# The second normalisation moved into the last slots of the local-attention layers, the router product into the capped attention

### What does this kernel compute?

```python
x = L0_attn_x
xn = _layernorm(x, axis=-1)
x = x + _L0_attn_ref(xn, ...) + _L0_ffn_ref(xn, ...)   # causal attention; six layers of windowed attention and gated FFN
xn = _layernorm(x, axis=-1)
x = x + _L1_attn_ref(xn, ...) + _L1_ffn_ref(xn, ...)   # capped attention; router with 16 experts, top 4
```

### What does the change do?

The block `second_norm` is gone. Its work is cut into four chunks of 256 tokens, and each chunk's steps stand by name in the slots 47 to 50 of the windowed layers, in strings `TAIL` that take the place of EVEN and ODD there. On VectorE: `Na` adds `xaT` to `branchT`, `Nc` adds the transposed sum to `m.x`, `Ns` makes the statistics, `No` adds the chunk to the own tokens, `Ne` scales, `Nh` adds the transposed chunk to the own columns (now in the second quarter of `m.xnT`). On TensorE: `Nb` transposes the sum into `b_psA`, `Nf` the scaled tiles into `b_psB`. ScalarE's `Ng` writes them, times the norm weights, over `branchT`, which the projections then read in place of `m.xrT`. GpSimd's `Np` is the power.

The plain layer norm of the own tokens, its transposes, the router product and the sigmoid become steps of the capped attention. They use two PSUM banks of the scores' second buffer, so the second group of scores waits for them. The weights of the capped attention load into memory that is free by then: `c_wqkv` into `w_raw` at the start of the last layer, the rest over `rot_base` after the last windows' copies. Only the experts' weights are loaded at the start of the capped attention. The barrier between second norm and capped attention is gone with the block, and so is ScalarE's table load at the end of slot 49.

```diff
+                if place == 0 and layer == LAYERS - 1:
+                    sp.wait_ge(w_split, START + 3 * LAYERS)
+                    sp.dma_start(m.c_w, d["c_wqkv"]).then_inc(m.c_w_in, 16)
...
+            sp.wait_ge(table_done, tile(TILES))
+            for place, name in ((m.norm_w, "c_norm_w"), (m.share, "share"), (m.c_gamma, "c_gamma"), (m.c_wo, "c_wo"),
+                                (m.router_w, "router_w")):
+                sp.dma_start(place, d[name]).then_inc(m.small_in, 16)
+            sp.dma_start(m.r_bias, d["router_bias"].partition_broadcast(P)).then_inc(m.small_in, 16)
+            sp.wait_ge(m.c_w_in, 16)
+            sp.wait_ge(m.small_in, 6 * 16)
...
+            def late_sum(c):
+                pe.wait_ge(n_sum, c + 1)
...
+                if c >= 2:
+                    pe.wait_ge(n_x, c - 1)
+                for j in range(TF):
+                    last = nc.tensor.transpose(psA[:, c % 2 * BANK + j * P:c % 2 * BANK + (j + 1) * P],
+                                               m.branchT[:, c * FCH + j * P:c * FCH + (j + 1) * P], m.ident[:, :])
+                last.then_inc(n_xps, 1)
+            def late_normal(c):
+                pe.wait_ge(n_xr, c + 1)
+                if c >= 2:
+                    pe.wait_ge(n_xrT, c - 1)
+                for j in range(TF):
+                    last = nc.tensor.transpose(psB[:, c % 2 * BANK + j * P:c % 2 * BANK + (j + 1) * P],
+                                               normal_tiles(c)[:, j, :], m.ident[:, :])
+                last.then_inc(n_rps, 1)
...
+            def late_out(c):
+                act.wait_ge(n_rps, c + 1)
+                act.wait_ge(m.small_in, 6 * 16)
+                nc.scalar.activation(m.branchT[:, late(c)], psB[:, c % 2 * BANK:c % 2 * BANK + FCH], ACT.Copy,
+                                     scale=m.norm_w).then_inc(n_xrT, 1)
+            TAIL = {0: "shift F norm Ng0 B Ng1", 1: "G0 Ng2 G1 G2", 2: "Ng3"}
...
+            def late_statistics(c):
+                for j in range(TF):
+                    last = nc.vector.bn_stats(late_stats[:, j, :], m.x[:, TF * c + j, :])
+                late_chain.link(last)
+                for j in range(TF):
+                    last = nc.vector.bn_aggr(late_mv[:, c, j, :], late_stats[:, j, :])
+                late_chain.link(last)
+                late_chain.link(nc.vector.tensor_scalar(least[:, c, 0, :], late_mv[:, c, :, 1], LN_EPS, None, ALU.add))
+                nc.vector.scalar_tensor_tensor(out=least[:, c, 1, :], in0=least[:, c, 0, :], scalar=RMS_EPS,
+                                               in1=late_mv[:, c, :, 1], op0=ALU.mult, op1=ALU.add).then_inc(n_least, 1)
+            def late_own(c):
...
+                if c == 0:
+                    dve.wait_ge(m.small_in, 6 * 16)
+                    late_chain.link(nc.vector.tensor_scalar(own_x, part, m.share[:, 0:1], None, ALU.mult))
...
+            TAIL = {-1: "w Na0 sums o0 U0 Na1 o1 U1 Nc0 Ns0 U2 No0", 0: "w Y Na2 Nc1 Ns1 moments Ne0 Ne1 Nc2 Ns2 No1 No2 Nh0 Ne2",
+                    1: "U0 Nh1 U1 U2 Nh2", 2: "Y Na3 Nc3 Ns3 No3 Ne3 Nh3"}
...
+            def late_pow(c):
+                pool.wait_ge(n_least, c + 1)
+                nc.gpsimd.tensor_tensor(late_scale[:, c, :], least[:, c, 1, :], m.minus_half[:, 0:TF], ALU.pow).then_inc(n_pow, 1)
...
+                if i == 1:
+                    pe.wait_ge(n_ready, 1)
+                    pe.wait_ge(score_done, 1)
...
+                if (g, step) == (1, "k0"):
+                    own_transposes()
+                if (g, step) == (0, "v1"):
+                    logits()
...
+                if (g, step) == (1, "k1"):
+                    own_normalise()
+                if (g, step) == (0, "T0"):
+                    scores_out()
...
+                if (g, step) == (0, "norms"):
+                    own_statistics()
+                if (g, step) == (0, "tq"):
+                    own_columns()
+                if (g, step) == (0, "route"):
+                    dve.wait_ge(score_done, 1)
...
-            second_norm(nc, m, d)
             capped_attention(nc, m, d)
```

More of the change, by code:

```diff
@@ L17 @@
 from contextlib import ExitStack
+import itertools
 import numpy as np
@@ L956, in down @@
                 last.then_inc(tr_ps, 1)
-            def slot(a):
-                for name in turns.steps(a):
+            def late_sum(c):
+                pe.wait_ge(n_sum, c + 1)
+                pe.wait_ge(sq_done, START + 2 * TILES)
+                pe.wait_ge(rot_done, START + 2 * TILES)
+                if c >= 2:
[12 more added lines that the diff above has]
+                last.then_inc(n_rps, 1)
+            TAIL = {-1: "G0 p0 p1 G1 a0 Nb0 U0 G2 a1 Nb1 o0 o1 U1 U2 w", 0: "Y F Nf0 Nf1 Nb2 B", 1: "G0 Nf2 G1 U0 G2 U1 U2",
+                    2: "Y Nb3 Nf3"}
+            def slot(a):
+                for name in TAIL.get(a - TILES, " ".join(turns.steps(a))).split():
+                    if name[0] == "N":
+                        (late_sum if name[1] == "b" else late_normal)(int(name[2]))
+                        continue
+                    if name not in turns.steps(a):
+                        continue
                     kind, g = name[0], int(name[1:] or 0)
@@ new lines, in late_normalise, with late_columns @@
+            def late_normalise(c):
+                dve.wait_ge(n_pow, c + 1)
+                if c >= 2:
+                    dve.wait_ge(n_rps, c - 1)
+                for j in range(TF):
+                    last = nc.vector.tensor_scalar(normal_tiles(c)[:, j, :], m.x[:, TF * c + j, :], late_mv[:, c, j, 0:1],
+                                                   late_scale[:, c, j:j + 1], ALU.subtract, ALU.mult)
+                last.then_inc(n_xr, 1)
+            def late_columns(c):
+                dve.wait_ge(n_xrT, c + 1)
+                own_columns, part = m.xnT[:, OWN:2 * OWN], m.branchT[:, late(c)]
+                if c == 0:
+                    late_chain.link(nc.vector.tensor_scalar(own_columns, part, m.share[:, 0:1], None, ALU.mult))
+                else:
+                    late_chain.link(nc.vector.scalar_tensor_tensor(out=own_columns, in0=part, scalar=m.share[:, c:c + 1],
+                                                                   in1=own_columns, op0=ALU.mult, op1=ALU.add))
```

245 lines of the change are left out of this document (113 added, 132 removed).

### Where does the old version spend its time?

The page is one execution under the profiler, slowest core; times in us unless marked ns, Lnnn a source line. Parts: engine busy times, 40 slices in busy tenths (PEclk is TensorE's granted clock), DMA queues, the critical chain, the costliest instruction groups (busy, mean ns, idle before and its releaser), DMA issues. The chain is left out here.

```text
span 1406.8 us, 33829 instructions; the slowest of 8 cores (1399.3 to 1406.8 us)
## 1 busy us (share of the span) xinstructions
PE 1282.1 (91%) x12884; PEld 984.5 (70%) x12884; DVE 1057.7 (75%) x1761; ACT 1088.4 (77%) x2096; POOL 821.0 (58%) x821
## 2 busy tenths in 40 slices
PE   3799999998599999999999999999999999479987
PEld 1555656564378788878887888788878887367867
DVE  3576666664688888888888888888888886458885
ACT  4788898885378888888888888888888887259984
POOL 3244444444967666667666667666666663147653
PEclk9899999999799999999999999999999999679998
DMA  4000000000722243234323432343233221310000
GB/s 137 6 7 8 8 9 8 3 3 2 167 61 62 62 106 76 62 77 107 76 65 75 109 81 62 80 112 77 67 74 71 62 62 32 117 45 1 2 1 4
DMA packets 214702, 79.05 MB, mean 56 GB/s; under 512 B 206736, under 2 KB 211088, under 8 KB 213392
## 3 DMA queue, kind: packets, MB, share of 16 engines
q1 hardware_dynamic: 214544, 76.90, 22.2%
HBM read 26.40 MB, written 0.13 MB: 19 GB/s over the span
## 5 line engine op out<-in xcount | busy, mean ns | idle before, releaser
L1291 POOL TENSOR_TENSOR b_t<-b_t 128x1024 f32<-128x1024 f32 x96 | 227.6, 2371 | 209.5 <-DVE b_t L1166 209.5
L541 POOL TENSOR_TENSOR a_prob<-a_prob,a_scale 128x1024 f32<-128x1024 f32 (+2 forms) x96 | 139.0, 1468 | 183.5 <-DVE a_scale L613 107.2
L1322 POOL TENSOR_TENSOR b_hat<-b_t,b_rn 128x1024 f32<-128x1024 f32 x96 | 180.8, 1905 | 3.8
L875 PE MATMUL b_psC<-ident,b_hat 128*128 128x128 f32 x768 | 115.3, 279 | 17.7 <-DVE b_hid L1230 6.6
L1019 ACT ACTIVATE b_KT<-b_psC 64x512 f32<-64x512 f32 x192 | 113.2, 590 | 21.8 <-PE b_psC L875 20.4
L585 DVE TENSOR_REDUCE a_nmax<-a_psS 128x2 f32<-128x1024 f32 (+2 forms) x96 | 91.2, 956 | 47.8 <-PE a_psS L397 38.8
L1004 ACT ACTIVATE b_probT<-b_psC 128x512 f32<-128x512 f32 x192 | 111.3, 593 | 13.1 <-PE b_psC L875 12.5
L875 PE MATMUL b_psC<-ident,b_prob 128*128 128x128 f32 x768 | 115.4, 278 | 5.0 <-ACT b_hid L1082 3.7
L488 ACT ACTIVATE a_prob<-a_psS,a_nmax 128x512 f32<-128x512 f32 (+2 forms) x192 | 110.2, 585 | 12.0 <-DVE a_nmax L585 11.2
L875 PEld LDWEIGHTS b_psC<-ident,b_hat 128*128 128x128 f32 x768 | 89.2, 142 | 39.5 <-issue 23.4
L875 PEld LDWEIGHTS b_psC<-ident,b_prob 128*128 128x128 f32 x768 | 86.8, 140 | 30.5 <-issue 14.0
(11 more groups left out here) (258 smaller groups left out, 3580.9 us busy)
## 6 DMA issues: line engine op xcount, KB each, us to landing
b_win<-b_v SPq DMA_DIRECT2D x288, 128.0 KB, 3.0
b_win<-b_v SPq DMA_DIRECT2D x192, 64.0 KB, 2.6
b_w_raw<-in_b_wqkv SPq DMA_DIRECT2D x5, 1536.0 KB, 7.4
b_wo<-in_b_wo SPq DMA_DIRECT2D x6, 512.0 KB, 3.9
l_w_gu<-in_e_gate_up SPq DMA_DIRECT2D x1, 2304.0 KB, 17.4
b_w<-in_b_w SPq DMA_DIRECT2D x6, 341.0 KB, 3.5
b_w_raw<-in_b_wqkv SPq DMA_DIRECT2D x3, 512.0 KB, 7.3
l_w<-in_c_wqkv SPq DMA_DIRECT2D x1, 1536.0 KB, 10.3
```

The lines of the kernel that those rows point to most:

```text
L541: nc.gpsimd.tensor_tensor(x, x, spread(scale[:, i % 2, c, :], 2, n), ALU.mult).then_inc(norm_done, 1)
L875: last = nc.tensor.transpose(dst[:, j * P:(j + 1) * P], src(j), m.ident[:, :])
L1291: nc.gpsimd.tensor_tensor(t1[:, x, :], t1[:, x, :], t2[:, x, :], ALU.add).then_inc(add_done, 1)
L1322: nc.gpsimd.tensor_tensor(hat[:, u, 1 - x, :].rearrange("p (hp e f) -> p e hp f", e=2, f=DH), t1[:, x, :].rearrange("p (e hp f) -> p e hp ...
```

### What were the times without the change?

| | us |
|---|---|
| median of 3 runs | 1404.93 |
| lowest, highest | 1403.74, 1407.99 |
| the profiled execution | 1408.57 |
| its span on the slowest core (core 2) | 1406.8 |
| spans of the eight cores | 1399.3 to 1406.8 |
| TensorE busy in the span | 1282.1 (91%) |
| VectorE, ScalarE, GpSimd busy | 1057.7 (75%), 1088.4 (77%), 821.0 (58%) |

### What was expected?

Around the removed border no engine bounds the kernel, but one chain of single steps across engines. -20.97 + 6.15 + 3.05 + 1.15 = -10.6 us gave 1394.3 or, with a caution, 1396.4; forecast 1395, own range 1392.5 to 1398.

### Did it help?

New time over old: 0.9951, so close to no change.

The changed kernel takes 1399.17 us in the median of 6 runs (1398.82 to 1399.49), the kernel before 1404.99 in 6 runs beside it (1403.74 to 1408.03). The ratio is 0.9951 (95% interval 0.994 to 0.9962): faster by 5.8 us, where 10 had been forecast. The profiled execution took 1398.82; its cores lie 2 us apart, where those of before lay 7.5 apart (1399.3 to 1406.8).

A forecast was written before the change was run, and what follows sets the result against it.

The forecast's parts named there:

- The block goes, 20.97 us: Between the last `Y` and the first projection: the second norm with its barriers disappears whole, 20.97 us on core 2.
- It lay 3.64 above the median, which gives 1394.3: Whole kernel: the profiled execution, 1408.57, would become 1398.0; taking off its 3.64 above the median gives 1394.3.
- The caution of the prediction: Small loads: 2.1 of the 20.97 us are a longer wait core 0 lacked; without it gain 8.5, median 1396.4.
- Behind the last `Y`, 6.15: Behind the last `Y`: chunk 3's chain and a barrier replace the block, 6.15 us, ends 5.5 and 7.0.
- The chunks in the slots, 3.05: Slots 47 and 48: pieces of the other three chunks delay the last FFN by 3.05 us, ends 2.4 and 4.5.
- the 0.4: Slot 47: added transposes on TensorE and work on VectorE make residual and `Y` about 0.4 us later.
- The capped attention's start, 1.15: ScalarE ahead of the first tanh: table load and sigmoid, 1.48 less 0.33 idle, cost 1.15 us, ends 0.5 and 2.0.
- No cost behind the first tanh: Capped attention, from the first tanh to the last of 32: forecast difference 0.
- What costs nothing: Loads of `c_wqkv`, small loads and experts' weights, at their new places: no added time.
- The tail costs more than counted: Rival: half clock through the last `Y`, longer tail and tanh delay, some table switch; 3.2 to 4.5 more, 1399; chance 0.17.
- drain behind the table load: ScalarE before the first tanh: about 1380 ns on top of the load's 1283 ns, by the skill's rule; time 1.4 us higher.
- TensorE warms earlier: Rival: added transposes and the shorter gap raise TensorE's clock sooner, for the projections and second gate; 1392.5; chance 0.14.

The follow-up runs named there:

- e4: The kernel before with only its three small loads moved from the second normalisation's start to the end of the windowed layers' queue; ratio to the kernel before 1.000.
- e7: The changed kernel with only chunk 2's transposes, and the copy and columns that follow, moved behind the gates; ratio to the kernel before 0.9942.
- e3: The changed kernel with the same work on chunks 0 to 2 in another order within the last slots; ratio to the kernel before 0.9928.
- e9: The changed kernel with GpSimd's third addition of the third pair replaced by a fill of ones; VectorE's row 0.69 us, whole time not compared.
- e1: The changed kernel with GpSimd's third addition of every pair forced behind VectorE's fourth sum; ratio to the kernel before 0.9962.
- e12: The changed kernel with 32 waits, met at once, added to VectorE's program ahead of the capped attention's loop; two executions, 1398.25 and 1401.62 us.
- e8: The changed kernel with another chunk order, the sigmoid one step earlier, and GpSimd's third addition forced behind VectorE's sum except in the last pair; median 1392.7 us.

### Why was the prediction right and wrong?

- **The block goes, 20.97 us.** Wrong in size for the whole. It is core 2's value, with 3.07 us of waiting for loads; the median core had 18.52, four of the eight 18.1. This is 2.4 of the miss by the stages.
- **"It lay 3.64 above the median, which gives 1394.3."** The step that failed. The 3.64 and the longer wait were largely the same thing: the profiled execution lay high because three cores waited long (e4). The longer wait was 2.85 rather than the 2.1 of the prediction, which took core 0 (0.98) for the short case; half of the cores waited 0.2. Whoever takes the wait away with the block must not take the distance from the median off as well. The caution of the prediction (1396.4, and 1397.2 with 2.85) was the better sum, and I averaged it away to 1395. With it stood a term at nothing, the tanhs below.
- **Behind the last `Y`, 6.15.** Right: 6.57, of which 0.2 is the barrier.
- **The chunks in the slots, 3.05.** Right in its places behind the residual, low in size: 3.7. The residual's own start doesn't show the 0.4. The statistics came 1.66 later instead of 1.6, the first gate 2.12 instead of 2.0, the second 3.3 instead of 2.65; the clock stayed at 0.50 up to 1212, as feared in the upper end, but cost only some 0.2 behind the second gate. e7 gives that place 1.15 us, e3 all of the order 3.0.
- **The capped attention's start, 1.15.** Right: 1.08. Keeping it as a cost was right for this kernel; that it could be hidden in the 1.89 us of idle time one copy earlier was to be read in the kernel before, on core 2:

```profile
1253.87 1.38 ACT L1773 ACTIVATE c_K_parts<-c_psP,c_factor 64x512 fp32r<-64x512 f32 x2 [1.89 <-PE c_psP L1722]
```

- **No cost behind the first tanh.** Missed: 1.07, of which 0.87 is one step, at the meeting of two additions of the third pair. No step that the diff adds stands there.
- **What costs nothing** (the large loads, the small ones): right; no load is the releaser of a chunk's step.
- **The rivals.** 1399 is the time of *The tail costs more than counted*, but not for its reason: the tail was 0.4 over and the slots 0.6, and there was no drain behind the table load. (The prediction names this rival the third; it stands second.) *TensorE warms earlier* is refuted by the windows: 0.50 up to 1212, where it was 0.78 at 1208 before.

With the right terms the sum is -18.5 + 6.6 + 3.7 + 1.1 + 1.1 - 0.2 = -6.2 from a median of 1405, 1398.8; measured 1399.2.

### What carries over to other kernels?

Take a removed wait at the size that the median core and the median execution have it, and don't also subtract the profiled execution's distance from the median: the two can be the same wait. When new work is put into waits of a chain, order it so that each engine's step on the chain comes first and the filling work behind it; the amount mattered little here (3.0 of 3.7 us were order). When steps of two engines that both read SBUF start within 0.1 us of each other, take both outcomes into the range: it was 0.87 us here, and an edit elsewhere in one engine's program decided it.

### What did the runs show of the hardware?

- **One reader at a time.** A VectorE sum of two SBUF tiles took 1.80 us when GpSimd's addition had started 0.02 earlier, GpSimd's took 1.75 instead of 1.28 when VectorE had started 0.08 earlier, and VectorE was not held up when GpSimd only wrote (e9, 0.69). With GpSimd's start 0.77 behind VectorE's neither was longer (0.69 and 1.29, e1). The Trainium skill, SBUF — State Buffer, Who interferes with whom, states that a VectorE instruction with two SBUF inputs contends with a GpSimd instruction that reads SBUF, not with one that only writes. The traces agree.
- **A start can hang on what else stands in the engine's program.** 0.43 against 0.34 us between the same two operations, gone with 32 idle waits ahead (e12). That it is the instruction's place there is the likely reading; what in the place matters was not tried.
- **ScalarE goes on right behind a table load.** The load of 1.28 us started at 1243.38, the sigmoid at 1244.67, 0.01 after its end. The drain that the prediction names is not seen.
- **Steps of half a microsecond.** From the last tanh to the experts' first product a core takes 11.4 or 11.9 us in the kernel before and the changed one alike, with two of sixteen cores between; in e8 five of eight lie between. The last output projection (L1775) takes 0.68 us on core 0 of e3, where it is 11.36, and 1.19 on core 0 of the changed kernel, where it is 11.88: the granted clock there is 0.92 in the one (1359.2 to 1360.2) and 0.50 in the other (1364.0 to 1365.5). What decides it is open.
